# Eight-head attention: each head's scores from its own 32 rows of q and k, keys kept without zeros

## The chip, the cores and the metric
One Trainium2 chip, 8 cores, the same program on each with its own batch element and no traffic between them. The metric is the device time in microseconds of the slowest core, the median of several runs.

## What is computed
An audio tower: a convolution over 375 frames leaves 367 frames of 128 channels, and four layers of attention or state space and feed-forward follow, all in float32. The change is in one of them, the full attention of layer 2, on the normed input of one batch element:

```
D_MODEL = 128
HEADS = 8
D_K = D_MODEL // HEADS
...
Q = jnp.einsum('bnd,hdk->bhnk', latent, q_proj) + q_bias[None, :, None, :]
K = jnp.einsum('bnd,hdk->bhnk', latent, k_proj) + k_bias[None, :, None, :]
V = jnp.einsum('bnd,hdk->bhnk', latent, v_proj) + v_bias[None, :, None, :]
S = jnp.einsum('bhqk,bhmk->bhqm', Q, K) / D_K ** 0.5
P = jax.nn.softmax(S, axis=-1)
out = jnp.einsum('bhqm,bhmk->bhqk', P, V)
out = jnp.transpose(out, (0, 2, 3, 1)).reshape(b, n, d)
return out @ out_w.T
```

## The kernel before
Each layer is a stage; an engine enters the next stage when all are through with the one before. Inside, each engine runs its own list in order and waits on semaphores. Activations lie with channels on the 128 partitions and frames along the free axis (367, padded to 384, three chunks of 128).

In `full_attention` the eight heads form two groups n of four. A group's q and k come out of one projection each (L1618): head r of the group has partitions 32r to 32r+31, of which 16 hold its 16 channels. Row 16 of a head is 1 in k and 0 in q; q's row later takes the negated row maximum, so that the product brings the shift of the softmax with it. q is one tile of 128 partitions for each group. k has a copy of its own for each head, cleared by GpSimd (L1544), in which only the head's 32 rows are filled: heads 0 and 1 of a group by VectorE (L1712), heads 2 and 3 by ScalarE (L1679). A product of all 128 rows of q with such a copy is the score of one head.

The work goes in units: two heads (r = 0, 1 or 2, 3) of a group and one chunk of 128 frames, 12 units, two products each, into two neighbouring banks of PSUM. Three such pairs of banks go round (`RING`). Every unit is made twice. *Plain* scores (`scores`, L1565; queries on partitions, 367 keys) only serve the row maxima, which VectorE reads out of PSUM (L1697). *Transposed* scores (`scores_t`, L1575; keys on partitions, 384 queries) go through ScalarE's exponential (L1686) and then, as the moving operand, into the products with v (`use_probs`, L1591), four heads in four groups of 32 columns. Between them, for each group, the maxima are turned by TensorE (`turn_maxima`, L1582) and added to q by VectorE (`shift`, L1702). The values' projection (L1626, L1627, the second with one row for the bias) stands behind the first unit.

TensorE's order is: plain 0; values; plain 1 to 7; turn the first maxima; transposed 0, plain 8, transposed 1, plain 9 and so on to plain 11; then transposed 4 to 11. From transposed 3 on the products of a pair of units with v stand behind every second transposed unit, one pair late; the second maxima, the first denominators (L1601) and their spreading (L1608) stand between them.

Of the kernel before, what the change touches and what calls it, by code (L numbers as in the profile page):

```python
# [15 lines left out]
ALU = mybir.AluOpType  # L16
ACT = mybir.ActivationFunctionType
AX_X = mybir.AxisListType.X

CORES, IN_LEN, IN_CH, TAPS, DIM = 8, 375, 64, 9, 128  # L20
FRAMES = IN_LEN - TAPS + 1
# [3 lines left out]
PADDED = CHUNKS * DIM  # L25
# [1455 lines left out]
def full_attention(nc, g):  # L1481
# [6 lines left out]
    heads, d_k, block_rows, groups = 8, 16, 32, 2  # L1488
    per = heads // groups
# [3 lines left out]
    RING, PROJ_BANKS, V_BANK, PV_BANKS, OUT_BANK = 3, ((4, 5), (2, 3)), 6, (6, 7), 0  # L1493
    PROBS = 6
    w = g.att2
    with ExitStack() as ctx:
        s = Stage(nc, ctx, "att2")
        qb = s.sb("qb", [DIM, groups])
        q = [s.sb(f"q{n}", [DIM, PADDED]) for n in range(groups)]
        k = s.sb("k", [DIM, heads, PADDED])  # L1500
        va = s.sb("va", [DIM, CHUNKS, groups, per, block_rows])
        neg_max = s.sb("neg_max", [DIM, CHUNKS, groups, DIM])
        probs = [s.sb(f"probs{n}", [DIM, 2, PADDED]) for n in range(PROBS)]
        sums, rden = s.sb("sums", [DIM, groups, PADDED]), s.sb("rden", [DIM, groups, CHUNKS, per])
        rden_wide = s.sb("rden_wide", [DIM, CHUNKS, per, block_rows])
        norm = LayerNorm(nc, g, s, g.hidden, g.normed)
        (ready, proj_ready, proj_read, k_cleared, k_read, v_read, scored, maxed, neg_ready, shifted, t_ready, exped,
         pv_ready, sums_copied, den_ready, inverted, spread, divided, out_ready, added, step) = (s.sem(n) for n in (
             "ready", "proj_ready", "proj_read", "k_cleared", "k_read", "v_read", "scored", "maxed", "neg_ready",
             "shifted", "t_ready", "exped", "pv_ready", "sums_copied", "den_ready", "inverted", "spread", "divided",  # L1510
             "out_ready", "added", "step"))
        block = ctx.enter_context(nc.Block())
# [18 lines left out]
        def block_of(r):  # L1531
            return slice(r * block_rows, (r + 1) * block_rows)
# [8 lines left out]

        @block.gpsimd
        def _(pool):
            nc.gpsimd.memset(k[:, :, :], 0.0).then_inc(k_cleared, 1)  # L1544
            nc.gpsimd.memset(va[:, :, :, :, :], 0.0).then_inc(ready, 1)
            nc.gpsimd.memset(neg_max[:, :, :, :], 0.0).then_inc(ready, 1)
            pool.wait_ge(ready, 2)
            nc.gpsimd.memset(va[:, :, :, :, d_k:d_k + 1], 1.0).then_inc(ready, 1)
            nc.gpsimd.memset(g.wave_pick[:, :, :], 0.0).then_inc(ready, 1)
            pool.wait_ge(ready, 4)  # L1550

        @block.tensor
        def _(pe):
# [6 lines left out]
            def scores(u):  # L1560
                n, c, r = parts_of(u)
                bank_free(place["plain", u])
                bank = bank_of("plain", u)
                for i in range(2):
                    ins = nc.tensor.matmul(g.ps[:, bank + i, 0:FRAMES], q[n][:, c * DIM:(c + 1) * DIM],  # L1565
                                           k[:, n * per + r + i, 0:FRAMES], start=True, stop=True)
                ins.then_inc(scored, 1)

            def scores_t(u):
                n, m, r = parts_of(u)  # L1570
                pe.wait_ge(shifted, n + 1)
                bank_free(place["transposed", u])
                bank = bank_of("transposed", u)
                for i in range(2):
                    ins = nc.tensor.matmul(g.ps[:, bank + i, 0:PADDED], k[:, n * per + r + i, m * DIM:(m + 1) * DIM], q[n][:, :],  # L1575
                                           start=True, stop=True)
                ins.then_inc(t_ready, 1)

# [39 lines left out]
                    nc.tensor.matmul(g.ps[:, PROJ_BANKS[n][i], 0:PADDED], proj[:, n, :], g.normed[:, :], start=True,  # L1618
                                     stop=True).then_inc(proj_ready, 1)

            pe.wait_ge(proj_read, 3)
            pe.wait_ge(k_read, 2)
            scores(0)
            for c in range(CHUNKS):
                out = g.ps[:, V_BANK, c * DIM:(c + 1) * DIM]
                nc.tensor.matmul(out, g.normed[:, c * DIM:(c + 1) * DIM], w.wv[:, :], start=True, stop=False)  # L1626
                ins = nc.tensor.matmul(out, g.ones[0:1, :], w.vbias[:, :], start=False, stop=True)  # L1627
            ins.then_inc(proj_ready, 1)
            pe.wait_ge(proj_read, 6)
            pe.wait_ge(k_read, 4)  # L1630
            for kind, u in order[1:]:
                if (kind, u) == ("transposed", 0):
                    pe.wait_ge(v_read, 1)
# [28 lines left out]
        @block.scalar  # L1662
        def _(act):
            def copy_sums(n):
                act.wait_ge(pv_ready, (n + 1) * CHUNKS)
                nc.scalar.copy(sums[:, n, :], g.ps[:, PV_BANKS[n], 0:PADDED]).then_inc(sums_copied, 1)

            norm.scalar(act)
            act.wait_ge(step, 1)
            for n in range(groups):  # L1670
                act.wait_ge(proj_ready, 2 * n + 1)
                nc.scalar.activation(q[n][:, :], g.ps[:, PROJ_BANKS[n][0], 0:PADDED], ACT.Identity, scale=d_k ** -0.5,
                                     bias=qb[:, n:n + 1]).then_inc(proj_read, 1)
                act.wait_ge(proj_ready, 2 * n + 2)
                act.wait_ge(k_cleared, 1)

                for r in range(per // 2, per):
                    mine = block_of(r)
                    nc.scalar.activation(k[mine, n * per + r, :], g.ps[mine, PROJ_BANKS[n][1], 0:PADDED], ACT.Identity,  # L1679
                                         bias=w.qk_bias[mine, 1, n:n + 1]).then_inc(proj_read, 1)  # L1680
            for u in range(units):
                act.wait_ge(t_ready, u + 1)
                if u >= PROBS:
                    act.wait_ge(pv_ready, (u - PROBS) // pairs + 1)
                bank = bank_of("transposed", u)
                nc.scalar.activation(probs[u % PROBS][:, :, :], g.ps[:, bank:bank + 2, 0:PADDED], ACT.Exp).then_inc(exped, 1)  # L1686
                if u == group_units + 1:
                    copy_sums(0)
            copy_sums(1)

        @block.vector
        def _(dve):
            def find_maxima(u):
                n, c, r = parts_of(u)
                dve.wait_ge(scored, u + 1)
                bank, row = bank_of("plain", u), r * block_rows + d_k
                nc.vector.tensor_reduce(neg_max[:, c, n, row:row + block_rows + 1:block_rows], g.ps[:, bank:bank + 2, 0:FRAMES],  # L1697
                                        AX_X, ALU.max, negate=True).then_inc(maxed, 1)

            def shift(n):  # L1700
                dve.wait_ge(neg_ready, n + 1)
                nc.vector.tensor_tensor(q[n][:, :], q[n][:, :], g.ps[:, PV_BANKS[n], 0:PADDED], ALU.add).then_inc(shifted, 1)  # L1702

            dve.wait_ge(w.loaded, w.loads)
            nc.vector.tensor_scalar(qb[:, :], w.qk_bias[:, 0, :], d_k ** -0.5, None, ALU.mult).then_inc(step, 1)
            norm.vector(dve)
            dve.wait_ge(k_cleared, 1)
            for n in range(groups):
                dve.wait_ge(proj_ready, 2 * n + 2)
                for r in range(per // 2):  # L1710
                    mine = block_of(r)
                    nc.vector.tensor_scalar(k[mine, n * per + r, :], g.ps[mine, PROJ_BANKS[n][1], 0:PADDED],  # L1712
                                            w.qk_bias[mine, 1, n:n + 1], None, ALU.add).then_inc(k_read, 1)
            dve.wait_ge(ready, 3)
            for u in range(units):
                find_maxima(u)
                if u == 0:
                    dve.wait_ge(proj_ready, 5)
                    src = g.ps[:, V_BANK, 0:PADDED].rearrange("p (c n r k) -> p c n r k", c=CHUNKS, n=groups, k=d_k)
                    for n in range(groups):  # L1720
                        ins = nc.vector.tensor_copy(va[:, :, n, :, 0:d_k], src[:, :, n, :, :])
                    ins.then_inc(v_read, 1)
                if u == group_units + 1:
                    shift(0)
            shift(1)
            for n in range(groups):
                dve.wait_ge(den_ready, n + 1)
                nc.vector.reciprocal(rden[:, n, :, :], g.ps[:, PV_BANKS[n], 0:CHUNKS * per].rearrange("p (c r) -> p c r", r=per)
                                     ).then_inc(inverted, 1)
                dve.wait_ge(inverted, 2 * n + 1)  # L1730
                nc.vector.tensor_copy(rden_wide[:, :, :, :], rden[:, n, :, :].unsqueeze(3)
                                      .broadcast_to([DIM, CHUNKS, per, block_rows])).then_inc(inverted, 1)
                dve.wait_ge(spread, n + 1)
                nc.vector.tensor_tensor(sums[:, n, :], sums[:, n, :], g.ps[:, PV_BANKS[n], DIM:DIM + PADDED], ALU.mult
                                        ).then_inc(divided, 1)
            dve.wait_ge(out_ready, 1)
            nc.vector.tensor_tensor(g.hidden[:, :], g.hidden[:, :], g.ps[:, OUT_BANK, 0:FRAMES], ALU.add).then_inc(added, 1)
            dve.wait_ge(added, 1)
# [484 lines left out]
```

## Time and profile before

| | |
|---|---|
| median of 3 runs | 754.26 us (752.05 to 754.9) |
| profiled execution | 760.7 us |
| its span, slowest core (core 7) | 758.9 us |
| spans of the eight cores | 751.7 to 758.9 us |
| attention stage on core 7 | about 519 to 579 us of the span |

The span is the time from the first to the last instruction of a core. A group's row gives busy time, the mean of one instruction, and the idle time of its engine just ahead of it with what ended it. TensorE's float32 product shows as two records with two weight loads. Records of products overlap, since a record reaches to the end of its result; the distance of their starts is what the array takes for one. The granted clock is a share of 2.4 GHz.

### The profile page before, as it was taken

The page shows a single profiled execution, that of the slowest core. Times are in us where ns is not written, and L with a number is a line of the kernel's source. Part 1 is how long each engine was busy: PE and PEld are TensorE (multiplying, and loading weights), DVE is VectorE, ACT ScalarE, POOL GpSimd, SP SyncE. Part 2 cuts the span into 40 slices and gives each one's busy share as a digit, 9 for nine tenths or more (in the row PEclk, how much of TensorE's full clock was granted, in tenths as well). Part 3 has the DMA queues.
Part 4 walks back from the last instruction along what each step waited for, and adds up shares of the span by engine and source line. Part 5 has one row for each costly group of instructions (what it writes and reads, how often), then busy time and mean ns, then how long its engine had stood idle before and what let it go on. Part 6 is the DMA issues. An engine that isn't in the chain of part 4 may idle for free. (4 is left out here: it accounts for less than half of the span.)

```text
span 758.9 us, 7632 instructions; the slowest of 8 cores (751.7 to 758.9 us)
## 1 busy us (share of the span) xinstructions
PE 579.4 (76%) x2298; PEld 325.4 (43%) x2298; DVE 577.3 (76%) x963; ACT 307.6 (41%) x682; POOL 361.0 (48%) x310
## 2 busy tenths in 40 slices
PE   5866778879678798972777789979996444558997
PEld 3433334434334365531333347866644000006786
DVE  7699999999999956469999964783514999982312
ACT  5266426335400006054554414422133556664532
POOL 6877757575555001016999921213001888860000
PEclk9879999998988699865788889995999555557999
DMA  4300000000000008300000000005100000000000
GB/s 115 114 0 0 0 1 0 0 1 0 0 1 0 0 1 238 116 1 1 0 0 1 0 0 2 1 1 150 74 1 0 1 0 1 1 0 1 1 1 10
DMA packets 8122, 15.90 MB, mean 21 GB/s; under 512 B 3889, under 2 KB 6674, under 8 KB 7314
## 3 DMA queue, kind: packets, MB, share of 16 engines
q1 hardware_dynamic: 8082, 15.42, 6.9%
q8 instruction: 18, 0.29, 0.2%
q14 instruction: 22, 0.18, 0.1%
HBM read 15.23 MB, written 0.19 MB: 20 GB/s over the span
## 5 line engine op out<-in xcount | busy, mean ns | idle before, releaser
L698 POOL TENSOR_TENSOR phz_state<-phz_u,phz_drive 128x736 f32<-128x736 f32 x64 | 101.4, 1618 | 42.3 <-DVE phz_u L765 39.2
L518 PE MATMUL ps<-phz_state,ident 128*128 128x368 f32 x256 | 110.1, 558 | 13.5 <-DVE phz_z L781 12.2
L801 DVE TENSOR_TENSOR_SCAN ps<-ps,phz_state 128x384 f32<-128x384 f32 x128 | 115.4, 947 | 0.1
L1137 POOL TENSOR_TENSOR ssm_h<-ssm_u,ssm_b_lane 128x734 f32<-128x734 f32 x32 | 91.5, 2898 | 6.7 <-DVE ssm_u L1193 6.2
L1786 PE MATMUL ps<-wave_wav,wave_pick 128*32 128x367 f32 x256 | 46.4, 820 | 53.0 <-ACT wave_wav L1816 52.9
L1070 PE MATMUL ps<-ssm_hc,ident 128*128 128x367 f32 x128 | 58.5, 590 | 27.6 <-DVE ssm_hc L1201 27.6
L1209 DVE TENSOR_TENSOR_SCAN ssm_h<-ssm_d_a,ssm_h 128x734 f32<-128x734 f32 x32 | 72.0, 2254 | 0.0
L518 PEld LDWEIGHTS ps<-phz_state,ident 128*128 128x128 f32 x256 | 49.8, 215 | 51.0 <-issue 27.3
L1816 ACT ACTIVATE wave_wav<-wave_idx,wave_minus_pi 128x1468 f32<-128x1468 int32 x32 | 48.5, 1519 | 38.4 <-DVE wave_idx L1894 36.2
L1832 POOL TENSOR_SCALAR wave_t<-normed,wave_w_t,wave_b_t 128x367 f32<-128x367 f32 x16 | 30.1, 1880 | 69.2 <-DVE normed L402 55.4
L772 DVE TENSOR_TENSOR phz_state<-ps,phz_turn 128x736 f32<-128x736 f32 x64 | 59.2, 924 | 2.2
L509 PE MATMUL ps<-phz_v_parts,phz_to_lanes 96*128 96x367 bf16 x64 | 21.8, 354 | 39.3 <-DVE phz_u L765 39.3
L1846 POOL TENSOR_TENSOR wave_idx<-wave_t,wave_magic_col 128x734 f32<-128x734 f32 x32 | 50.5, 1595 | 0.0
L1070 PEld LDWEIGHTS ps<-ssm_hc,ident 128*128 128x128 f32 x128 | 26.0, 225 | 52.5 <-DVE ssm_hc L1201 41.9
L1894 DVE TENSOR_SCALAR wave_idx<-wave_idx 128x1468 int32<-128x1468 int32 x32 | 47.3, 1481 | 0.0
L1296 PEld LDWEIGHTS ps<-moe_w,moe_hid 128*128 128x128 f32 x384 | 45.2, 192 | 3.8 <-issue 0.5
L532 PE MATMUL ps<-phz_z,phz_row_pick 128*128 128x367 f32 (+3 forms) x160 | 45.9, 420 | 0.0
L1786 PEld LDWEIGHTS ps<-wave_wav,wave_pick 128*32 128x32 f32 x256 | 6.5, 140 | 91.9 <-ACT wave_wav L1816 84.2
L1296 PE MATMUL ps<-moe_w,moe_hid 128*128 128x128 f32 x384 | 45.4, 275 | 0.3 <-DVE moe_acc L1448 0.3
L1286 PE MATMUL ps<-normed,moe_w 128*128 128x367 f32 x128 | 42.6, 476 | 0.5 <-DVE normed L402 0.5
L130 ACT ACTIVATE phz_prod<-phz_turn 128x32 f32<-128x32 f32 (+1 forms) x192 | 41.5, 307 | 0.6 <-POOL phz_turn L124 0.5
L1339 ACT ACTIVATE moe_hid<-ps,moe_b 128x367 f32<-128x367 f32 x64 | 33.6, 564 | 19.2 <-PE ps L1286 18.2
(428 smaller groups left out, 1063.6 us busy)
## 6 DMA issues: line engine op xcount, KB each, us to landing
moe_w<-in_moe_w SPq DMA_DIRECT2D x4, 2048.0 KB
moe_w<-in_moe_w SPq DMA_DIRECT2D x2, 1024.0 KB, 7.1
phz_wk<-in_wk_w SPq DMA_DIRECT2D x1, 512.0 KB, 4.2
phz_wq<-in_wq_w SPq DMA_DIRECT2D x1, 512.0 KB, 5.8
moe_gamma<-in_moe_gamma SPq DMA_DIRECT2D x1, 512.0 KB
moe_b<-in_moe_b SPq DMA_DIRECT2D x1, 512.0 KB
tok_w<-in_tok_kernel SPq DMA_DIRECT2D x1, 256.0 KB, 3.6
ssm_w_in<-in_ssm_w_in SPq DMA_DIRECT2D x1, 256.0 KB, 2.5
```

Of the source, the lines that this page charges most:

```text
L518: ins = nc.tensor.matmul(g.ps[:, Z_BANK, 0:TILES * SPAN].rearrange("p (a c) -> p a c", c=SPAN), g.ident[:, :], state[h % 2][:, part, c, :, ...
L698: ins = nc.gpsimd.tensor_tensor(state[h % 2][:, :, c, :, TERMS:], u[h % 2][:, :, c * SPAN:(c + 1) * SPAN].unsqueeze(1).broadcast_to(shape) ...
L772: tt(state[h % 2][:, :, c, :, TERMS:], scanned_state()[:, :, :, TERMS:], g.turn_tab[pair % TABLES][:, :, side * TILES:(side + 1) * TILES, ...
L801: nc.vector.tensor_tensor_scan(g.ps[:, STATE_BANK + part, 0:SCANNED], decays(h), mine, 0.0, ALU.mult, ALU.add).then_inc(scanned, 1)
L1070: ins = nc.tensor.matmul(g.ps[:, Y_BANKS[k], 0:FRAMES], g.ident[:, :], hc[st % RING][:, k, :], start=(st == 0), stop=(st == states - 1))
L1137: nc.gpsimd.tensor_tensor(h[st % 4][:, :, :], u[:, :, :], b_lane[st % RING][:, :].unsqueeze(1).broadcast_to([DIM, parts, FRAMES]), ALU.mul ...
L1209: nc.vector.tensor_tensor_scan(flat, d_a[st % RING][:, :, :].rearrange("p k t -> p (k t)"), flat, 0.0, ALU.mult, ALU.add).then_inc(scanned, 1)
L1296: ins = nc.tensor.matmul(out, hid[e % 2][:, k, c * DIM:(c + 1) * DIM], w.w2[:, e, k, :], start=(k == 0), stop=(k == inner - 1))
L1786: ins = nc.tensor.matmul(g.ps[group * rows:(group + 1) * rows, SUM_BANK, 0:FRAMES], g.wave_pick[:, part, n * rows:(n + 1) * rows], wav[i % ...
L1816: nc.scalar.activation(wav[i % 2][:, :, :, :], idx[i % ring][:, :, :, :], ACT.Sin, scale=step_angle, bias=minus_pi[:, 0:1]).then_inc(wave_ ...
L1846: nc.gpsimd.tensor_tensor(idx[i % ring][:, 1, :, :].bitcast(F32), t[i % ring][:, :, :], magic_col[:, :].unsqueeze(2).broadcast_to([DIM, ha ...
L1894: nc.vector.tensor_scalar(idx[i % ring][:, :, :, :], idx[i % ring][:, :, :, :], steps - 1, None, ALU.bitwise_and).then_inc(index_ready, 1)
```

## The change
k becomes one tile for each group, filled by one VectorE instruction with all 128 rows. GpSimd's clearing, its semaphore, and ScalarE's part are gone. Both kinds of scores take the head's 32 partitions of q and of k instead of 128. Waits on the counts of copies follow.

```
-        k = s.sb("k", [DIM, heads, PADDED])
+        k = [s.sb(f"k{n}", [DIM, PADDED]) for n in range(groups)]
...
-            nc.gpsimd.memset(k[:, :, :], 0.0).then_inc(k_cleared, 1)
...
-                    ins = nc.tensor.matmul(g.ps[:, bank + i, 0:FRAMES], q[n][:, c * DIM:(c + 1) * DIM],
-                                           k[:, n * per + r + i, 0:FRAMES], start=True, stop=True)
+                    mine = block_of(r + i)
+                    ins = nc.tensor.matmul(g.ps[:, bank + i, 0:FRAMES], q[n][mine, c * DIM:(c + 1) * DIM], k[n][mine, 0:FRAMES],
+                                           start=True, stop=True)
...
-                    ins = nc.tensor.matmul(g.ps[:, bank + i, 0:PADDED], k[:, n * per + r + i, m * DIM:(m + 1) * DIM], q[n][:, :],
+                    mine = block_of(r + i)
+                    ins = nc.tensor.matmul(g.ps[:, bank + i, 0:PADDED], k[n][mine, m * DIM:(m + 1) * DIM], q[n][mine, :],
...
-            pe.wait_ge(proj_read, 3)
-            pe.wait_ge(k_read, 2)
+            pe.wait_ge(proj_read, 1)
+            pe.wait_ge(k_read, 1)
             scores(0)
...
-            pe.wait_ge(proj_read, 6)
-            pe.wait_ge(k_read, 4)
+            pe.wait_ge(proj_read, 2)
+            pe.wait_ge(k_read, 2)
...
-                act.wait_ge(proj_ready, 2 * n + 2)
-                act.wait_ge(k_cleared, 1)
-
-                for r in range(per // 2, per):
-                    mine = block_of(r)
-                    nc.scalar.activation(k[mine, n * per + r, :], g.ps[mine, PROJ_BANKS[n][1], 0:PADDED], ACT.Identity,
-                                         bias=w.qk_bias[mine, 1, n:n + 1]).then_inc(proj_read, 1)
...
-            dve.wait_ge(k_cleared, 1)
             for n in range(groups):
                 dve.wait_ge(proj_ready, 2 * n + 2)
-                for r in range(per // 2):
-                    mine = block_of(r)
-                    nc.vector.tensor_scalar(k[mine, n * per + r, :], g.ps[mine, PROJ_BANKS[n][1], 0:PADDED],
-                                            w.qk_bias[mine, 1, n:n + 1], None, ALU.add).then_inc(k_read, 1)
+                nc.vector.tensor_scalar(k[n][:, :], g.ps[:, PROJ_BANKS[n][1], 0:PADDED], w.qk_bias[:, 1, n:n + 1], None, ALU.add
+                                        ).then_inc(k_read, 1)
```

TensorE's list keeps its products and their order. On ScalarE, at the start of the stage between the copies of q and the first exponentials, the change reads:

```order
-L1672 ACTIVATE att_q<-ps,att_qb 128x384
-L1679 ACTIVATE att_k<-ps,att_qk_bias 32x384 x2
-L1672 ACTIVATE att_q<-ps,att_qb 128x384
-L1679 ACTIVATE att_k<-ps,att_qk_bias 32x384 x2
-L1686 ACT_TABLE_LOAD
-L1686 ACTIVATE att_probs<-ps 128x768 x8
-L1666 COPY att_sums<-ps 128x384
-L1686 ACTIVATE att_probs<-ps 128x768 x4
-L1666 COPY att_sums<-ps 128x384
+L1673 ACTIVATE att_q<-ps,att_qb 128x384 x2
+L1680 ACT_TABLE_LOAD
+L1680 ACTIVATE att_probs<-ps 128x768 x8
```

The four copies of keys are gone, and what stood behind them keeps its order. On VectorE, from the end of the norm to the first maxima, stood before:

```order
 L402 TENSOR_TENSOR normed<-normed,ps 128x367
-L1712 TENSOR_SCALAR att_k<-ps,att_qk_bias 32x384 x4
-L1697 TENSOR_REDUCE att_neg_max<-ps 128x2
-L1721 COPY att_va<-ps 128x3x4x16 x2
-L1697 TENSOR_REDUCE att_neg_max<-ps 128x2 x7
-L1702 TENSOR_TENSOR att_q<-att_q,ps 128x384
```

and stands now:

```order
+L1703 TENSOR_SCALAR att_k<-ps,att_qk_bias 128x384 x2
+L1691 TENSOR_REDUCE att_neg_max<-ps 128x2
+L1712 COPY att_va<-ps 128x3x4x16 x2
+L1691 TENSOR_REDUCE att_neg_max<-ps 128x2 x7
+L1696 TENSOR_TENSOR att_q<-att_q,ps 128x384
```

Four copies of 32 rows became two of 128 rows, one for each group; the rest only changed its line numbers.

## Rows read from the trace of the kernel before

**Rows 1.** The page of the slowest core: the span, and TensorE's busy time.
```profile
span 758.9 us, 7632 instructions; the slowest of 8 cores (751.7 to 758.9 us)
...
PE 579.4 (76%) x2298; PEld 325.4 (43%) x2298; DVE 577.3 (76%) x963; ACT 307.6 (41%) x682; POOL 361.0 (48%) x310
```

**Rows 2.** Busy time in four stretches of the attention, granted clock (PEclk) after it.
```profile
533.89:544.40 10.51, 9.57 (x35) 6.07 (x35) 7.65 (x10) 0.00 (x0) 0.00 (x0) 1.00 0.12 49
544.40:555.27 10.87, 10.87 (x40) 6.07 (x40) 2.77 (x3) 3.25 (x4) 0.00 (x0) 1.00 0.00 0
555.27:560.61 5.34, 4.70 (x24) 2.42 (x22) 1.48 (x2) 1.62 (x2) 0.00 (x0) 1.00 0.00 0
560.61:573.61 13.00, 13.00 (x68) 6.36 (x69) 1.15 (x3) 5.35 (x7) 0.00 (x0) 1.00 0.00 1
```

**Rows 3.** Groups by form, 527 to 578 us: xcount, busy us, mean ns, idle before.
```profile
L1575 PE MATMUL ps<-att_q,att_k 128*128 128x384 f32 x48 | 17.2, 494 | 1.6 <-DVE att_q L1702 1.6
L1565 PE MATMUL ps<-att_k,att_q 128*128 128x367 f32 x48 | 16.1, 478 | 0.2 <-DVE att_k L1712 0.2
L1697 DVE TENSOR_REDUCE att_neg_max<-ps 128x2 f32<-128x734 f32 x12 | 11.1, 924 | 11.8 <-PE ps L1565 11.8
L1686 ACT ACTIVATE att_probs<-ps 128x768 f32<-128x768 f32 x12 | 9.7, 812 | 28.9 <-PE ps L1575 28.9
L1565 PEld LDWEIGHTS ps<-att_k,att_q 128*128 128x128 f32 x48 | 8.9, 190 | 6.6 <-ACT att_k L1679 0.8 <-issue 0.6
L1712 DVE TENSOR_SCALAR att_k<-ps,att_qk_bias 32x384 f32<-32x384 f32 x4 | 2.4, 607 | 3.3 <-PE ps L1618 3.2
```

**Rows 4.** Timeline of the stage's start: start us, us, engine, line, xcount, [idle before].
```profile
527.21 1.49 PE L1618 MATMUL ps<-normed,att_wk 128*128 128x384 f32 x2
...
528.80 2.53 DVE L1712 TENSOR_SCALAR att_k<-ps,att_qk_bias 32x384 f32<-32x384 f32 x4 [3.15 <-PE ps L1618]
...
529.20 0.81 PE L1618 MATMUL ps<-normed,att_wk 128*128 128x384 f32 x2
...
530.20 1.47 PE L1565 MATMUL ps<-att_k,att_q 128*128 128x367 f32 x4 [0.19 <-DVE att_k L1712]
...
531.50 0.38 PE L1626 MATMUL ps<-att_wv,normed 128*128 128x128 f32 x2
...
531.82 0.48 PE L1627 MATMUL ps<-att_vbias,ones 1*128 1x128 f32 x2
...
532.23 0.49 PE L1626 MATMUL ps<-att_wv,normed 128*128 128x128 f32 x2
...
533.89 8.90 PE L1565 MATMUL ps<-att_k,att_q 128*128 128x367 f32 x28
...
534.00 0.62 DVE L1721 COPY att_va<-ps 128x192 f32<-128x192 f32 x2 [1.30 <-PE ps L1627]
...
535.43 0.92 DVE L1697 TENSOR_REDUCE att_neg_max<-ps 128x2 f32<-128x734 f32 x1 [0.81 <-PE ps L1565]
```

**Rows 5.** Timeline of the end of the plain scores.
```profile
542.63 0.83 PE L1582 MATMUL ps<-ident,att_neg_max 128*128 128x128 f32 x6
542.83 0.93 DVE L1697 TENSOR_REDUCE att_neg_max<-ps 128x2 f32<-128x734 f32 x1 [0.31 <-PE ps L1565]
543.79 0.56 DVE L1702 TENSOR_TENSOR att_q<-att_q,ps 128x384 f32<-128x384 f32 x1
```

**Rows 6.** Timeline around the first products with probabilities, TensorE.
```profile
553.46 0.85 PE L1591 MATMUL ps<-att_probs,att_va 128*32 128x384 f32 x8
554.24 0.58 PE L1565 MATMUL ps<-att_k,att_q 128*128 128x367 f32 x1
```

**Rows 7.** Stretches of core 1 (two) and of the slowest core's wave stage.
```profile
567.50:571.50 4.00, 2.63 (x16) 1.94 (x15) 1.15 (x3) 0.24 (x1) 0.00 (x0) 1.00 0.00 0
571.50:574.90 3.40, 3.10 (x12) 2.32 (x11) 1.34 (x6) 0.94 (x1) 0.00 (x0) 0.50 0.00 0
...
590.00:690.00 100.00, 51.74 (x274) 10.31 (x274) 90.24 (x94) 61.10 (x53) 76.37 (x48) 0.50 0.00 1
```

## The prediction on record, made before the changed kernel ran

> **What bounds the kernel now.** I read the page first: span 758.9 us on the slowest core, TensorE busy for 76% of it, in stages with different limits [rows 1]. The change touches one stage, the eight-head attention, so only this stage's rows can price it.
>
> The view by stretches comes next [rows 2]. From 533.89 to 573.61 us TensorE is busy for 9.57 of 10.51, 10.87 of 10.87, 4.70 of 5.34 and 13.00 of 13.00 us; VectorE and ScalarE are far from full. The groups by form say what it does there [rows 3]: 48 records of the plain scores and 48 of the transposed ones, two records (passes) for each product in the program. The maxima (12 of 0.925 us) idled 11.8 us ahead of them for L1565, the exponentials (12 of 0.812 us) 28.9 us for L1575. So the score products bound the stage.
>
> Their pitch: 28 records fill 8.90 us [rows 4], and maxima start at 535.43 and 542.83 us, six pitches apart [rows 4, 5]. That is 1.233 us for a unit (two heads, four passes), 0.308 us a pass; a transposed pass, 384 columns, scales to 0.322.
>
> **What the change does to a product.** A head's product used all 128 rows of the array, 96 of them with zeros. Now it uses 32, the two heads of a unit lie in different rows and write to different banks, and so may stream side by side. A product alone streams as many columns as before and gains nothing; all depends on the overlap. No row of before shows products in different row groups side by side. The bounds are: no overlap, 1.23 us a unit; full overlap of two, 0.62. The nearest row is L1591, where four heads lie in four column groups: eight passes of 384 columns, which one after the other would take 8 x 0.322 = 2.58 us, and the next product starts 0.78 us after the first [rows 6]. That is 0.64 for two rounds and 0.14 over. I take the same for rows: a unit costs 0.62 to 0.65 us, 0.61 to 0.64 less than now. Its four weight loads still fit: records of 0.190 us [rows 3] that today lie under the passes.
>
> In sentences that the sum doesn't need: the Trainium skill, "TensorE: Matmul & The Clock Gate", Part 3, Measured speedup vs the span model, states 3.07x for four row groups, not 4x. If two lost as much in proportion (77%), a unit would take 0.80 us, and by that page, as an estimate, the sum would come out near 744 us. The row of L1591 shows 2.58 / 0.78 = 3.3x for four column groups.
>
> **The change part by part.**
>
> *Keys out of PSUM.* Removed: GpSimd's clearing of the keys (ended before they are needed), four ScalarE copies and two of four VectorE ones. Today VectorE's four take 2.53 us from 528.80, 0.63 each, and scores(0) starts at 530.20, when the second and ScalarE's two are done. One VectorE copy with 128 rows and the same 384 columns I price like one with 32: keys ready at 529.43. The array has taken the last projection pass by 529.20 + 2 x 0.32 = 529.84 [rows 4]; scores(0) goes then, 0.36 us sooner. If the 128-row copy took twice as long, keys would be there at 530.06, and 0.2 us of it is lost.
>
> *scores(0).* 530.20 to 531.50 today; one head's two passes less: -0.61.
>
> *Switches of shape.* The values' products alternate 128 rows (L1626) and 1 row (L1627): records start at 531.50, 531.82, 532.23 [rows 4]. Two 128-column passes start 0.41 us apart there; in L1582 six such passes fill 0.83 us, 0.11 each [rows 5], so a switch costs 0.41 - 0.22 = 0.2 us. New: projection to scores(0), and scores(0) to values, +0.4; values to scores(1) ends and begins with few rows, -0.2 or nothing; denominators to the ninth pair, +0.2. After each shift of q a switch lies behind the wait for VectorE. So +0.4 in all, 0.2 of it ahead of the plain scores. The rule that a change of tiling mode drains the array stands in the Trainium skill, "TensorEngine Tiling (Array Packing)", Tiling Modes, Key Properties; the trace agrees, at 0.2 us each.
>
> *Plain scores 1 to 7.* First maximum of this row at 535.43. It comes sooner by 0.36 + 0.61 - 0.2 and by the head that unit 1 itself no longer takes in series (0.61): 1.4 us, 534.0. VectorE is free by then: its two copies of the values (0.62 us from 534.00 [rows 4]) move forward too, by some 0.8. From there TensorE makes a unit in 0.65 us and VectorE needs 0.925 and the 0.03 that lie between its instructions (2.53 / 4 - 0.607, [rows 3, 4]): **VectorE becomes the bound of these units**, pitch 0.955 instead of 1.233, six pitches, -1.67. The shift of q follows the last maximum directly (542.83 + 0.93, then 543.79 [rows 5]), so transposed(0) starts 1.4 + 1.7 = 3.1 us sooner.
>
> *Alternating part, 544.40 to 555.27.* Four transposed and four plain units. Each gives up 0.61 us: -4.9. What is late next: VectorE has one maximum for two units (0.96 of 1.30 us), ScalarE one exponential (0.81). Three pairs of banks go round, so three units take at least one circuit: first pass 0.31, last record 0.47, some 0.1 for loads, hand-over 0.04, maximum 0.925, hand-over 0.05, 1.9 us or 0.63 a unit. This is just my unit, and a faster one would be worth nothing here.
>
> *Transposed units 4 to 11, 555.27 to 573.61.* Eight units, 0.64 each: -5.1. ScalarE has six exponentials and one copy from 560.61 on, 5.35 us [rows 2], in some 9 us instead of 13.00; the probabilities' products use those of the pair before and don't wait. The switch costs +0.2.
>
> Everything behind (second denominators, output, next norm) keeps its length and moves forward.
>
> **Sum:** 3.1 + 4.9 + 5.1 - 0.2 = 12.9 us, and 0.2 off for the switches behind the two shifts: 12.7. Against the profiled execution's 760.7 us this gives 748.0; the median of the runs shown is 754.26, 6.4 below it with the same stage in it, so I predict 754.26 - 12.7 = **741.5 us**.
>
> **The rivals.**
>
> *Four heads at once.* Units follow in other row groups (r = 0, then 2), so pairs of transposed units could overlap too. In the plain and alternating parts VectorE and the banks' circuit forbid any gain. The four pairs from unit 4 on could each lose another 0.6, of which ScalarE's 2 x 0.84 a pair takes some back: 2 us more, 739.5. Against it: each unit waits for its banks. 12%.
>
> *Staggered.* The second head starts only when the first one's first pass is through, and nothing overlaps from unit to unit: three passes in series, 0.93 us. The plain part stays at VectorE's pitch but starts 0.6 later, the other sixteen units lose 0.28 each, 4.5: 746.6. Against it: the four heads of L1591 would then take five rounds, 1.6 us, and took 0.78. It is open whether rows behave like columns. 15%.
>
> *No overlap.* The change doesn't do what it says: 1.23 us a unit, -0.36 at the keys, +0.4 to 0.6 at the switches: 754.3. For it: no row shows row groups at work together. 12%.
>
> *The clock, the other side.* TensorE was granted 1.00 through this stage. Two 384-column records of the projections fill 1.49 us at 0.50 (1.2 GHz) and 0.81 at 1.00 [rows 4]; the distance of passes I take as doubled, 0.64. A pair side by side then takes 1.28 us, what it takes in series now. With a third to a half of the streaming gone, the engine might be granted the lower level: in the wave stage it is busy 51.74 of 100 us at 0.50, and on core 1, where 2.63 busy of 4.00 us went ahead, 3.4 us of this stage's end ran at 0.50 already [rows 7]. If it falls in the plain scores and stays: -1.4 kept, the 16 units and the pitch give nothing, six products with probabilities +0.64 each, six sets of three small ones +0.64 each, two output products +0.6 each: +8.9, net +7.5, 761.8. It decides if the clock falls before about 547 us; from there what was won (8.0) covers what is lost. Against it: at VectorE's pitch records would still cover about 0.8 of 0.955 us, more than in either row, and in the alternating part nearly everything. 6%. A fall of some us at the stage's end costs 1 us and is in the range.
>
> **How the numbers follow.** My forecast has 52% (741.5, own range 739 to 744), the rivals 12, 15, 12 and 6, and 3 for what I don't see. A run of this kernel tells 0.5%, 3.8 us, from no change. Faster by more: 52 + 12 + 15 + 2 = 81%. Within: the 12% without overlap and 1. Slower: 6%. The range from 738.5 to 748 takes in the forecast and both side cases, whose own scatter I put at 1.5 us, and leaves out no overlap and the clock: 80%.
>
> **What would show it.** Of the changed kernel: L1565 in pairs of records that start within 0.1 us of each other, in rows that name 32 rows; a unit every 0.65 us; maxima 0.955 us apart with no idle ahead of them; transposed(0) 11.5 us behind the last projection pass (529.84 to 544.40 today, 14.6); 0.50 nowhere between the projections and the output. Records in single file at 0.308 us mean no overlap, a unit every 0.93 the stagger. My number is wrong if row groups don't stream together, if maxima still wait for L1565, or if the clock falls.

## The result and the profile after

The changed kernel takes 741.78 us (median of 4, 741.63 to 744.24), the kernel before 754.58 on the same chip (4 runs, 752.05 to 756.51): ratio 0.984, 95% interval 0.981 to 0.988. The forecast was 741.5, range 738.5 to 748. The total is as forecast; two of the steps behind it aren't.

The page of the slowest core, now core 3, against [rows 1]. The other cores have 736.8 to 739.4 us.

```profile
span 742.4 us, 7621 instructions; the slowest of 8 cores (736.8 to 742.4 us)
...
PE 545.9 (74%) x2298; PEld 304.9 (41%) x2298; DVE 575.7 (78%) x961; ACT 304.2 (41%) x678; POOL 358.5 (48%) x309
```

TensorE is busy 33.5 us less (545.9 against 579.4), VectorE about as long as before. Only 13 us of this lie between the first projection record and the output's second product (49.4 us busy against 36.3); the rest is in stages that the change doesn't touch; core 7 of before had a lower mean clock over the whole span (0.829, core 3 here 0.854). Groups by form in the attention (xcount, busy us, mean ns, idle before), against [rows 3]:

```profile
L1565 PE MATMUL ps<-att_k,att_q 32*128 32x367 f32 x48 | 12.6, 788 | 0.0
L1691 DVE TENSOR_REDUCE att_neg_max<-ps 128x2 f32<-128x734 f32 x12 | 10.7, 921 | 7.2 <-PE ps L1565 7.1
L1576 PE MATMUL ps<-att_q,att_k 32*128 32x384 f32 x48 | 9.6, 668 | 1.3 <-DVE att_q L1696 1.3
L1680 ACT ACTIVATE att_probs<-ps 128x768 f32<-128x768 f32 x12 | 9.3, 815 | 19.8 <-PE ps L1576 19.8
```

The forms name 32 rows, so the change does what it says. The records of the 48 transposed passes cover 9.6 us instead of 17.2. The exponentials' idle time fell from 28.9 to 19.8, the maxima's from 11.8 to 7.1. But the plain records got longer, 788 ns instead of 478. The stretches of this core give the reason (TensorE, its weight loads, VectorE, ScalarE, GpSimd, then the granted clock), against [rows 2]:

```profile
516.00:529.20 13.20, 12.50 (x67) 8.84 (x68) 4.14 (x9) 3.39 (x6) 4.98 (x4) 0.89 0.66 210
529.20:546.30 17.10, 16.45 (x75) 7.91 (x71) 10.04 (x13) 3.25 (x4) 0.00 (x0) 0.50 0.21 86
546.30:570.00 23.70, 18.73 (x144) 11.01 (x136) 9.03 (x28) 10.62 (x17) 1.59 (x2) 1.00 0.00 1
```

**For 17.1 us, from the plain scores to just before the second group's maxima are turned, TensorE was granted 0.50** (the lower level, 1.2 GHz), where it had 1.00 before. It is so on all eight cores: the level falls 6 to 11 us behind the first projection record and comes back 13.7 us later on six cores, 17 us on cores 2 and 3.

The timeline of the same core, against [rows 4 to 6]:

```profile
525.12 0.81 PE L1619 MATMUL ps<-normed,att_wk 128*128 128x384 f32 x2
...
525.86 0.89 PE L1565 MATMUL ps<-att_k,att_q 32*128 32x367 f32 x4
...
529.96 6.16 DVE L1691 TENSOR_REDUCE att_neg_max<-ps 128x2 f32<-128x734 f32 x7
...
535.08 1.65 PE L1583 MATMUL ps<-ident,att_neg_max 128*128 128x128 f32 x6
...
536.77 0.56 DVE L1696 TENSOR_TENSOR att_q<-att_q,ps 128x384 f32<-128x384 f32 x1 [0.65 <-PE ps L1583]
...
537.38 1.77 PE L1576 MATMUL ps<-att_q,att_k 32*128 32x384 f32 x8 [0.65 <-DVE att_q L1696]
...
538.82 2.71 PE L1565 MATMUL ps<-att_k,att_q 32*128 32x367 f32 x8
...
540.30 0.92 DVE L1691 TENSOR_REDUCE att_neg_max<-ps 128x2 f32<-128x734 f32 x1 [2.98 <-PE ps L1565]
...
540.36 0.81 ACT L1680 ACTIVATE att_probs<-ps 128x768 f32<-128x768 f32 x1 [0.47 <-PE ps L1576]
...
544.23 1.51 PE L1592 MATMUL ps<-att_probs,att_va 128*32 128x384 f32 x8
...
546.96 1.51 ACT L1680 ACTIVATE att_probs<-ps 128x768 f32<-128x768 f32 x2 [1.81 <-PE ps L1576]
...
547.43 0.85 PE L1592 MATMUL ps<-att_probs,att_va 128*32 128x384 f32 x8
...
549.79 1.02 PE L1576 MATMUL ps<-att_q,att_k 32*128 32x384 f32 x8 [0.65 <-DVE att_q L1696]
...
550.75 0.85 PE L1592 MATMUL ps<-att_probs,att_va 111*32 111x384 f32 x8
...
557.41 0.88 PE L1658 MATMUL ps<-att_sums,att_wo 128*128 128x367 f32 x2
...
561.21 0.89 PE L1658 MATMUL ps<-att_sums,att_wo 128*128 128x367 f32 x2 [0.65 <-DVE att_sums L1725]
```

- 525.12 to 525.86: the first scores start 0.74 us after the last pair of projection records, before 1.00.
- 529.96, seven maxima back to back: VectorE bounds the plain scores, as forecast.
- 535.08: six passes of 128 columns take 1.65 us, 0.83 before; the low level. 544.23 (low) and 547.43 (back at 1.00) show it again: 1.51 and 0.85 us for the same eight passes.
- 549.79: eight passes, two whole units, in 1.02 us, and the next product starts 0.96 us after the first. Four heads lie side by side, not two.
- 537.38 and 538.82: the list has transposed 0, plain 8, transposed 1, plain 9. All eight passes of transposed 0 and 1 start first, within 1.44 us at the low level, and only then plain 8. Transposed 1 has other rows than the two units ahead of it and starts past plain 8. It isn't handed over sooner: its last record ends at 539.15, and ScalarE takes it at 540.36, when plain 8 has reached VectorE too (540.30).

For these parts the kernel before has these rows on its slowest core, which are not among those ahead of the prediction:

```profile
544.40 1.56 PE L1575 MATMUL ps<-att_q,att_k 128*128 128x384 f32 x4 [0.94 <-DVE att_q L1702]
...
557.07 0.81 ACT L1686 ACTIVATE att_probs<-ps 128x768 f32<-128x768 f32 x1 [2.69 <-PE ps L1575]
...
560.61 2.85 PE L1575 MATMUL ps<-att_q,att_k 128*128 128x384 f32 x8 [0.65 <-DVE att_q L1702]
...
563.39 0.85 PE L1591 MATMUL ps<-att_probs,att_va 111*32 111x384 f32 x8
...
573.64 0.86 PE L1657 MATMUL ps<-att_sums,att_wo 128*128 128x367 f32 x2
...
577.41 0.88 PE L1657 MATMUL ps<-att_sums,att_wo 128*128 128x367 f32 x2 [0.65 <-DVE att_sums L1734]
```

The eight passes at 560.61 held the array for 2.78 us, and at 544.40 transposed 0 stands alone, with its four passes. On core 3 the clock fell just before the seven maxima. Here is their row on core 4 of the changed kernel, where it fell at 530.00, in their middle:

```profile
526.36 5.93 DVE L1691 TENSOR_REDUCE att_neg_max<-ps 128x2 f32<-128x734 f32 x7
```

The Trainium skill, "TensorE: Matmul & The Clock Gate", Part 3, Measured speedup vs the span model, gives four row groups 3.07x. The trace nearly agrees: 2.78 us against 0.96 is 2.9x.

### The profile page after: what moved, and what is told of

The parts are those of the page before. It is cut to its first block and busy times, and to the rows that moved or that the text cites. A ratio compares the mean times of both kernels' runs of the same rounds, so it can differ in the third digit from the quotient of the medians.

```text
span 742.4 us, 7621 instructions; the slowest of 8 cores (736.8 to 742.4 us)
## 1 busy us (share of the span) xinstructions
PE 545.9 (74%) x2298; PEld 304.9 (41%) x2298; DVE 575.7 (78%) x961; ACT 304.2 (41%) x678; POOL 358.5 (48%) x309
## 5 line engine op out<-in xcount | busy, mean ns | idle before, releaser
L518 PE MATMUL ps<-phz_state,ident 128*128 128x368 f32 x256 | 107.2, 546 | 14.2 <-DVE phz_z L781 13.4
L1070 PE MATMUL ps<-ssm_hc,ident 128*128 128x367 f32 x128 | 49.4, 510 | 38.0 <-DVE ssm_hc L1201 38.0
L1807 ACT ACTIVATE wave_wav<-wave_idx,wave_minus_pi 128x1468 f32<-128x1468 int32 x32 | 48.5, 1519 | 38.4 <-DVE wave_idx L1885 36.2
L1070 PEld LDWEIGHTS ps<-ssm_hc,ident 128*128 128x128 f32 x128 | 22.7, 196 | 58.5 <-DVE ssm_hc L1201 50.2
L765 DVE SCALAR_TENSOR_TENSOR phz_u<-ps,phz_vb,phz_k_rep 128x367 f32<-128x367 f32 x64 | 37.4, 591 | 7.2 <-PE ps L509 7.1
```

The source lines that it names most:

```text
L518: ins = nc.tensor.matmul(g.ps[:, Z_BANK, 0:TILES * SPAN].rearrange("p (a c) -> p a c", c=SPAN), g.ident[:, :], state[h % 2][:, part, c, :, ...
L1070: ins = nc.tensor.matmul(g.ps[:, Y_BANKS[k], 0:FRAMES], g.ident[:, :], hc[st % RING][:, k, :], start=(st == 0), stop=(st == states - 1))
L1807: nc.scalar.activation(wav[i % 2][:, :, :, :], idx[i % ring][:, :, :, :], ACT.Sin, scale=step_angle, bias=minus_pi[:, 0:1]).then_inc(wave_ ...
```

## The experiments

All ratios are to the kernel before on the same chip. The first four ran on a chip whose runs scatter more (757 to 774 us for most of before), so these are read from the cores' timelines, in which the attention is the same to 0.01 us on cores with the same clock.

**e1: keys without zeros, but all rows.** In both kinds of scores the rows become 0 to 127:

```
-                    mine = block_of(r + i)
+                    mine = slice(0, DIM)
...
-                bank, row = bank_of("plain", u), r * block_rows + d_k
-                nc.vector.tensor_reduce(neg_max[:, c, n, row:row + block_rows + 1:block_rows], g.ps[:, bank:bank + 2, 0:FRAMES],
+                bank, row = bank_of("plain", u), r + d_k
+                nc.vector.tensor_reduce(neg_max[:, c, n, row:row + 2], g.ps[:, bank:bank + 2, 0:FRAMES],
```

> The keys of the changed kernel (one tile for each group, one copy out of PSUM), but both kinds of scores take all 128 rows of q and of this tile, so a unit's two products can't lie side by side. It leaves out the separation of the heads: every head of a group gets the sum of the four heads' scores, and only one row carries the shift. If the gain of the change is the overlap of row groups, what is left is the earlier start of the first scores, 0.3 us: 754.3 us, and the clock stays at 1.00 through the stage. Rival, the keys' copies and GpSimd's clearing were worth more than their place on the path shows: 750 us or less.

Measured: ratio 0.999, interval 0.995 to 1.003. From the first projection record to the first output product the attention takes 45.9 us on every core, and 46.5 on a warm core of before. The keys' part is worth this 0.6 us, hardly more than the 0.3 expected, and nothing that the total can tell. Core 4, the 50 us of the attention:

```profile
520.60:570.60 50.00, 47.14 (x203) 27.04 (x204) 16.24 (x24) 13.13 (x17) 2.63 (x1) 1.00 0.19 68
```

Products of 128 rows keep the clock at 1.00 throughout. The gain needs products of fewer rows; e2 tells whether it is their number or their place.

**e2: one row group for all,** in both kinds of scores:

```
-                    mine = block_of(r + i)
+                    mine = block_of(0)
```

> The changed kernel with rows 0 to 31 for every head and unit: products of 32 rows, none of which can lie beside another. It leaves out heads 1 to 3 of a group, which get head 0's scores. Theory overlap: passes start 0.31 to 0.32 us apart, a unit takes 1.23 us at full clock, no gain is left. Theory short product (32 rows stream faster by themselves): pitch well below 0.31 us and a time near 742. Of the clock: it fell to 0.50 on all cores of the changed kernel after the first 32-row scores. If products of 32 rows don't hold it, it falls here too and lasts to the end of the scores, and the kernel is slower than before, 765 to 778 us; if the fall came from VectorE's pauses, it stays at 1.00 here, where TensorE never pauses, and the time is 754.

Measured: ratio 1.045 (1.038 to 1.051), median 800.46; by the ratio 788 on the first chip. That is slower than any case of the prediction, and than the 778 at the top of this expectation. Core 7, the stretch from the first scores on:

```profile
523.60:598.60 75.00, 73.71 (x164) 35.84 (x164) 12.77 (x18) 10.57 (x14) 0.00 (x0) 0.50 0.00 1
```

and from its timeline:

```profile
564.16 5.32 PE L1576 MATMUL ps<-att_q,att_k 32*128 32x384 f32 x8
...
569.42 1.51 PE L1592 MATMUL ps<-att_probs,att_va 128*32 128x384 f32 x8
```

0.50 for 75 us, with records that cover 73.71 of them: TensorE hardly pauses. Eight passes take 5.3 us. Two things are shown. A 32-row product is no faster by itself: 0.66 us a pass at the low level is the 0.32 of before, doubled. And the clock needs no pause to fall: TensorE was working almost without a gap, on products of 32 rows one at a time. The Trainium skill, "TensorE: Matmul & The Clock Gate", Part 1, What's actually happening, says that a monitor sets the gate by how busy the engine has been; in this trace records that cover 73.71 of 75 us didn't bring 1.00. In e2 and e3, where neighbouring units have the same rows, the records keep the order of the list.

**e3: two row groups for all units,** in both kinds of scores:

```
-                    mine = block_of(r + i)
+                    mine = block_of(i)
```

> The changed kernel with the row groups of heads 0 and 1 for every unit, so that a unit's two heads may stream side by side, but no unit beside the next. It leaves out heads 2 and 3 of a group, which get the scores of 0 and 1. In the changed kernel two transposed units at full clock end within 1.0 us of their first record, four heads at once. If this comes from the other row groups, pairs of transposed units take 1.5 to 1.6 us here, the stage's last part (transposed 6 to output) gets longer by 1 to 2 us, and the time is 743 to 745. Rival, heads overlap irrespective of the row group: 742.

Measured: ratio 1.000 (0.997 to 1.004). Core 7 behind the fall, at 1.00:

```profile
559.57 1.56 PE L1576 MATMUL ps<-att_q,att_k 32*128 32x384 f32 x8
...
561.06 0.85 PE L1592 MATMUL ps<-att_probs,att_va 128*32 128x384 f32 x8
```

Two units take 1.49 us, start to start, against 0.96 with four groups: a unit's two heads overlap (0.75 us a unit against 1.39), and the units don't. That is the mechanism as expected. The total isn't: I expected 743 to 745. The low level, which I had left out of this sum, lasts 27 us on three cores and 44 on four. Core 2:

```profile
524.20:568.60 44.40, 43.10 (x159) 21.17 (x155) 12.00 (x16) 10.20 (x13) 0.00 (x0) 0.50 0.00 1
```

With two heads at a time the clock comes back late. On these four cores the last output product's second pass comes 55.7 to 56.3 us behind the first projection record, on the three with 27 us 48.2 to 48.5, before 50.7 to 50.9 on seven cores: the slowest cores take the whole gain away.

**e4: three products of 128 rows to hold the clock.**

```
                 if (kind, u) == ("transposed", 0):
                     pe.wait_ge(v_read, 1)
                     turn_maxima(0)
+                    nc.tensor.matmul(g.ps[:, PV_BANKS[1], 0:PADDED], g.ident[:, :], g.normed[:, :], start=True, stop=True)
...
                     scores(u)
+                    if u in (2, 5):
+                        nc.tensor.matmul(g.ps[:, PV_BANKS[1], 0:PADDED], g.ident[:, :], g.normed[:, :], start=True, stop=True)
```

> The changed kernel plus three products of 128 rows and 384 columns into an unused bank, after plain units 2 and 5 and behind the turn of the first maxima, each 0.64 us and two switches of shape. Theory: the clock's fall from about 10.5 to 24 us after the first projection costs 4 to 5 us in the alternating part; the three products hold it at 1.00 on most cores and cost 1 to 1.5 us, of which VectorE's pitch and the wait for the shift hide a part: 738 to 739.5 us. Rival, the clock falls all the same, or what is held is paid for: 741.5 to 743.5.

Measured: ratio 0.983 (0.975 to 0.991), from few runs, too wide to tell from the changed kernel or from the 738 to 739.5 us expected. The cores do tell. Core 1, the attention and the stretch behind it:

```profile
518.40:552.20 33.80, 31.09 (x208) 15.51 (x208) 15.55 (x24) 12.38 (x17) 2.27 (x1) 1.00 0.25 85
552.30:555.70 3.40, 3.21 (x10) 2.46 (x10) 0.67 (x2) 0.00 (x0) 0.00 (x0) 0.51 0.00 0
```

1.00 through the scores on seven cores, which fall only at 34 us, with the last output product. Transposed(0) and the fifth exponential there:

```profile
531.80 0.42 PEld L1576 LDWEIGHTS ps<-att_q,att_k 32*128 32x128 f32 x8 [1.24 <-DVE att_q L1699]
...
538.25 1.51 ACT L1683 ACTIVATE att_probs<-ps 128x768 f32<-128x768 f32 x2 [0.86 <-PE ps L1576]
```

6.45 us between them; on core 3 of the changed kernel 9.58 (537.38 to 546.96), on the six cores that fell later 10.0, before 12.67. TensorE's list is the same there. **So on core 3 the fall costs 3.1 us in this part**, and 0.7 ahead of it, where the turn of the maxima runs at the low level (from the end of the last maximum to transposed 0 1.26 us, in e4 0.51). Seven cores issue the last output product's second pass 34.7 to 34.8 us behind the first projection record, against 38.5 to 39.4. Core 0 fell all the same, 6.1 us behind the first projection record. The values with their one-row products stand just ahead of this:

```profile
527.50:537.80 10.30, 10.30 (x40) 4.56 (x33) 6.62 (x9) 0.00 (x0) 0.00 (x0) 0.50 0.41 174
```

**e5 to e8**, run together in 5 rounds. e5 is the changed kernel again.

> The changed kernel unaltered, as the measure for the three beside it on the same chip: 0.984 of the time before, the clock at 0.50 from about 6 or 10 to 24 us after the first projection on every core, second output product at 38.5 to 39.5 us.

e6 moves the bias of the values ahead, as one product:

```
+            nc.tensor.matmul(g.ps[:, V_BANK, 0:PADDED], g.ones[0:1, :],
+                             w.vbias[:, :].unsqueeze(1).broadcast_to([1, CHUNKS, DIM]), start=True, stop=False)
             for c in range(CHUNKS):
-                out = g.ps[:, V_BANK, c * DIM:(c + 1) * DIM]
-                nc.tensor.matmul(out, g.normed[:, c * DIM:(c + 1) * DIM], w.wv[:, :], start=True, stop=False)
-                ins = nc.tensor.matmul(out, g.ones[0:1, :], w.vbias[:, :], start=False, stop=True)
+                ins = nc.tensor.matmul(g.ps[:, V_BANK, c * DIM:(c + 1) * DIM], g.normed[:, c * DIM:(c + 1) * DIM], w.wv[:, :],
+                                       start=False, stop=(c == CHUNKS - 1))
```

> The changed kernel with the values' bias as one product of 1 row and 384 columns ahead of the three value products, in place of three of 128 columns between them: three or four switches of shape fewer at 0.2 us. Theory switches: the values take 1.5 us instead of 2.4, the first maximum of the row comes 0.8 us sooner, and if the clock falls as before the time is 0.8 us below the changed kernel's. Rival, the 0.2 us between the records isn't a switch but the length of a record: no gain.

e7 is e6 with e4's three products.

> e6 and the three products of 128 rows of e4 together. In e4 seven cores kept 1.00 through the scores, the second output product came at 34.8 us instead of 38.5 to 39.4; one core fell at 6.1 us, in the stretch of the values, and lost 3.3 us. Theory: the fall hangs on how much work of 128 rows lies in the stretch, and a shorter row of one-row products leaves less of a gap: second output product at 34.0 us on all cores, 4.5 to 5 us below the changed kernel: ratio to before 0.977 to 0.979. Rival: cores fall at 6.1 all the same, and the slowest core decides: 0.981 to 0.983.

e8 adds to e7, in the last loop:

```
                     turn_denominators(n)
+                    keep_clock(nc, g, 3)
                     spread_inverses(n)
+                    keep_clock(nc, g, 3)
```

> e7 and three products of 128 columns behind the second denominators and behind their spreading, where TensorE waits for VectorE; they write a bank that is free by then. On six cores of e4 the clock fell for 3.4 us at 34 us, just at the norm that follows, as it does on three to five cores of the changed kernel. Theory: the fall is put off beyond the norm and the norm takes 0.5 to 1 us less: second output product at 34.0, ratio 0.1 points below e7. Rival: the products lie on the path and cost what they give: same as e7.

| | median us | ratio, interval | last output product's second pass, us behind the first projection record |
|---|---|---|---|
| e5 changed again | 745.61 | 0.987 (0.983 to 0.990) | 38.5 to 39.4 |
| e6 bias first | 744.65 | 0.985 (0.981 to 0.988) | 36.4 to 38.4 |
| e7 bias first, filled | 742.64 | 0.981 (0.977 to 0.985) | 33.8 to 34.2 |
| e8 and tail filled | 740.96 | 0.980 (0.977 to 0.984) | 33.8 to 34.1 |

e6, core 1, the values:

```profile
522.28 0.81 PE L1625 MATMUL ps<-att_vbias,ones 1*128 1x384 f32 x2
523.02 0.94 PE L1628 MATMUL ps<-att_wv,normed 128*128 128x128 f32 x6
523.88 1.50 PE L1565 MATMUL ps<-att_k,att_q 32*128 32x367 f32 x12
```

From 522.28 to 523.88 they take 1.60 us, before 2.39 (531.50 to 533.89 [rows 4]): the 0.2 us a switch holds. On five cores the low level also ended 3.4 us sooner. In the total, 1.0 us is within the scatter.

In e7 no core fell before the last output product, as the theory had it. With the bias ahead (e6, e7, e8) no core fell at 6 us, where two of eight did in each trace of the changed kernel and one in e4. Yet e7's 0.981 is what the rival said and not the 0.977 to 0.979 of the theory, without the rival's condition: the slowest core of the trace lost its time elsewhere. Cores 4 and 0 in a stage that the change doesn't touch:

```profile
361.00:460.00 99.00, 76.37 (x234) 39.02 (x233) 89.08 (x71) 40.69 (x84) 78.13 (x27) 0.81 0.00 0
361.00:460.00 99.00, 67.47 (x260) 37.74 (x261) 85.82 (x76) 41.28 (x84) 73.35 (x28) 1.00 0.00 1
```

e8, core 0:

```profile
516.30:550.10 33.80, 32.12 (x218) 16.57 (x219) 15.79 (x24) 12.39 (x17) 2.21 (x1) 1.00 0.25 87
550.10:560.00 9.90, 5.35 (x36) 4.26 (x34) 6.85 (x21) 4.68 (x7) 3.18 (x3) 1.00 0.00 0
```

1.00 beyond the norm; in e7 cores 4 and 5 fell at 34 us. **e7 and e8 beat the changed kernel**: all their runs (737.1 to 743.16 and 734.85 to 741.79 us) lie below all of e5 (743.9 to 749.17), though the intervals of e8 and e5 just touch. Between the medians of e5 and e8 lie 4.7 us. In the profiled executions, each the fastest of its kernel, the eight cores have 729.2 to 733.1 us in e8 and 736.3 to 742.1 in e5. The intervals of e7 and e8 are almost one: the 0.1 points expected of the tail are not shown.

## Why the total was right and two steps were not

Counted from the last pair of projection records (529.20 before, 525.12 after) to the last output product, core 3 is 12.1 us shorter; the sum said 12.7. Where the clock held (e4, seven cores), it is 16.2 us.

- **Keys and first scores**: right. First scores 0.26 us sooner (0.36 forecast), first maximum of the row 1.39 (6.23 to 4.84; 1.4 forecast).
- **VectorE as the bound of the plain scores**: right as a mechanism; the size was off. Pitch, the distance of two starts, (6.16 - 0.93) / 6 = 0.87 us, and (5.93 - 0.93) / 6 = 0.83 on core 4, not 0.955: back-to-back reductions start before the record of the one ahead (0.92 us) ends. I had put a gap behind each, taken from the keys' copies. Worth 0.5 us more (2.2 instead of 1.67), which the turn at the low level gives back: 1.26 us from last maximum to transposed(0), before 0.64.
- **Alternating part, -4.9**: wrong in its working. Transposed(0) to the fifth exponential went from 12.67 to 9.58, -3.1. The step that failed is that the sum kept 1.00 throughout: what "The clock, the other side" describes, which I gave 6%, happened on every core. Its mechanism was right and its price wrong. I charged 1.28 us a unit and no return before the end; two units took 1.44 us at the low level (537.38 to 538.82), and the level came back by itself. Wrong too is that a faster unit "would be worth nothing here": at 1.00 the part loses 6.2 us (e4), more than forecast. Transposed 1 beside transposed 0, ahead of plain 8, fits this; no run separates it.
- **Transposed units to the output, -5.1 + 0.2 + 0.1**: mis-sized, by the rival "Four heads at once", 12%. From the fifth exponential to the first output product 16.57 us became 10.45, -6.1. Two units take 0.96 us, not 1.30; e3 shows that this needs four different row groups. ScalarE's exponentials now stand back to back (546.96: two in 1.51 us).
- **The switches**, 0.2 us each: right, by e6.
- **No overlap** and **Staggered**: refuted by the changed kernel's rows, by e2 and e3.

So the clock's fall took 3.1 + 0.7 = 3.8 us, and what I had sized too small gave 1.3 (alternating part at 1.00), 1.3 (transposed units) and 0.5 (pitch), 3.1. The two nearly cancelled; the number was near 741.5 by this luck. By the prediction's own last sentence a fall of the clock would have made it wrong. What was sound is that row groups overlap. Not settled is what a stretch must hold for the clock to stay: e1 and e2 show that the same list keeps it with 128 rows and loses it with 32, and e4 that a few products of 128 rows between them mostly hold it.

## What to carry to other kernels

Splitting a product's rows into groups gives nothing by itself and can cost the clock (e2: 4.5% slower than before). It pays only by what lies beside it: have as many different row groups, each with its bank, in the queue as the consumers can take, and read the pitch, not the records' length. Then look at the granted clock of the stretch: full records of few rows can lose the level that full rows had, and three full-row products of 0.6 us, in waits of the engine, bought back some 4 us here. Where a bound moves to VectorE, take its pitch from back-to-back instructions of the same kind.

## What the runs showed of the hardware

- TensorE at 0.50 for 75 us while its records cover 98% of the time (e2).
- Four row groups side by side: eight passes of 384 columns in 0.96 us at 1.00, start to start; two groups 1.49 (e3); one, at 0.50, 5.3 (e2).
- With different row groups TensorE starts a product past one that stands ahead of it in its list (537.38 and 538.82 of the changed kernel, and e4); with the same rows it doesn't (e2, e3).
- A change between 128 rows and few rows costs 0.2 us; taking four or so away saved 0.8 (e6).
- VectorE's maximum over 734 columns from PSUM: record 0.925 us, pitch 0.83 us back to back.
